# Moving the first loads and fills of two attention stages

**Trace summary.** The page is one execution under the profiler, slowest core; times in us unless marked ns, Lnnn a source line. Parts: engine busy times, 40 slices in busy tenths (PEclk is TensorE's granted clock), DMA queues, the critical chain, the costliest instruction groups (busy, mean ns, idle before and its releaser), DMA issues. The chain is left out here.

```text
span 3590.9 us, 103850 instructions
## 1 busy us (share of the span) xinstructions
PE 2949.3 (82%) x36990; PEld 2536.2 (71%) x36990; DVE 2525.7 (70%) x7510; ACT 1940.9 (54%) x4178; POOL 581.8 (16%) x721
## 2 busy tenths in 40 slices
PE   4439999999999996666637999999999999944298
PEld 3328999989999985444426888888888888733176
DVE  5558899989899892676746777778778777556311
ACT  1126777767777763323314667677677676622121
POOL 0133333333333230000021000000000000000123
PEclk8659999999999998767758999999999999966599
DMA  1132333333333222000011211111111112041570
GB/s 62 50 90 75 85 84 86 82 86 82 86 85 88 81 55 73 12 21 15 18 39 35 52 42 44 48 42 50 42 42 50 45 39 52 9 137 47 175 204 16
DMA packets 248622, 227.03 MB, mean 63 GB/s; under 512 B 82372, under 2 KB 241381, under 8 KB 247984
## 3 DMA queue, kind: packets, MB, share of 16 engines
q1 hardware_dynamic: 234784, 208.81, 21.2%
q0 software_dynamic: 13328, 11.56, 1.1%
HBM read 187.00 MB, written 33.42 MB: 61 GB/s over the span
## 5 line engine op out<-in xcount | busy, mean ns | idle before, releaser
L2034 DVE CUSTOM_DVE_ANT_0 xb_junk<-xb_ring,xb_mbias 128x372 bf16<-128x372 f32 (+2 forms) x1024 | 542.0, 572 | 193.3 <-PE xb_ring L1941 189.4
L1872 ACT ACTIVATE xb_P<-xb_sc 124x1024 f32<-124x1024 f32 (+1 forms) x416 | 405.1, 1022 | 215.7 <-PE xb_sc L1964 215.7
L879 PE MATMUL xa_acc<-xa_raw,xa_P 124*128 124x193 f32 x1664 | 315.6, 330 | 7.0 <-ACT xa_P L754 6.4
L1912 PE MATMUL xb_ring<-xb_whi,xb_xst 128*124 128x256 f32 (+1 forms) x1248 | 306.2, 296 | 6.2 <-issue 4.2
L1912 PE MATMUL xb_ring<-xb_xst,xb_whi 128*128 128x372 f32 (+2 forms) x768 | 261.5, 368 | 41.9 <-DVE xb_xst L2013 35.4
L1964 PE MATMUL xb_sc<-xb_qs,xb_kf 32*124 32x128 f32 x6656 | 280.5, 272 | 0.1
L879 PEld LDWEIGHTS xa_acc<-xa_raw,xa_P 124*128 124x128 f32 x1664 | 266.4, 189 | 18.4 <-ACT xa_P L754 12.0
L1941 PE MATMUL xb_ring<-xb_khi,xb_qhi 32*128 32x372 f32 (+2 forms) x1024 | 273.7, 439 | 4.8 <-DVE xb_maxes L2034 2.0
L1964 PEld LDWEIGHTS xb_sc<-xb_qs,xb_kf 32*124 32x124 f32 x6656 | 257.6, 182 | 0.3 <-issue 0.2
L1981 PE MATMUL xb_acc<-xb_P,xb_val 124*17 124x64 f32 x13312 | 243.8, 220 | 1.8 <-ACT xb_P L1872 1.2
L1912 PEld LDWEIGHTS xb_ring<-xb_whi,xb_xst 128*124 128x124 f32 (+1 forms) x1248 | 219.7, 185 | 32.5 <-issue 18.8
(11 more groups left out here) (432 smaller groups left out, 7744.7 us busy)
## 6 DMA issues: line engine op xcount, KB each, us to landing
xa_raw<-in_ctx SPq DMA_DIRECT2D x64, 279.0 KB
ex_w<-in_W SPq DMA_DIRECT2D x16, 1024.0 KB, 11.2
xa_raw<-in_ctx SPq DMA_DIRECT2D x32, 372.0 KB
xa_xTr<-in_ctxT SPq DMA_DIRECT2D x64, 186.0 KB
xb_raw<-in_ctxT SPq DMA_DIRECT2D x64, 186.0 KB, 2.9
xa_xTr<-in_ctxT SPq DMA_DIRECT2D x32, 248.0 KB, 2.7
xb_raw<-in_ctxT SPq DMA_DIRECT2D x32, 248.0 KB
xa_mask<-in_mask SPq DMA_DIRECT2D x32, 200.1 KB
```

What stands on the lines that cost most here:

```text
L879: i = nc.tensor.matmul(acc[:, o, :], w, raw[0:KEYS, t3, t, :], start=t == 0 and o == 0, stop=t == NKT - 1, skip_group_check=True)
L1872: nc.scalar.activation(P[0:w, pbuf(t, p), :].rearrange("p (r n) -> p r n", r=4), sc[0:w, :, half], ACT.Exp).then_inc(sem("exped"), 1)
L1912: i = nc.tensor.matmul(out, l, r, start=k == 0, stop=k == 4)
L2034: v.tensor_tensor_reduce(out=junk[:, k, 0:w], in0=ring[f % 3][:, 0:w], in1=mbias[:, p, k0:k0 + w], scale=1.0, scalar=-3.0e38, op0=ALU.add, ...
```

**Old kernel.**

- median of 3 runs: 3585.74 us (3584.31 to 3587.82)
- profiled execution: 3592.71 us, of it the span of the trace 3590.9 us
- busy, share of the span: PE 82%, PEld 71%, DVE 70%, ACT 54%, POOL 16%
- mean granted TensorE clock: 0.892 of full speed
- `lp` / `xa` head and batches / `gf` / `xb` on: 0 / 168 / 1397 / 1866 us

**Computes.**

```python
x = x + _L0_xattn_ref(ctx_768, _layernorm(x), mask_BxS2_bk0, ...)   # latents attend to context and to themselves, 4 heads of 64
x = x + _L0_attn_ref(_layernorm(x), ...)                            # gated linear attention
x = x + _L0_ffn_ref(_layernorm(x), ...)                             # quantized FFN with a convolution
x = x + _L1_xattn_ref(_layernorm(x), ctx_768, mask_BxS2_bf1, ...)   # latents attend to context, 16 heads of 16
x = x + _L1_attn_ref(_layernorm(x), ...)                            # Laplacian attention
x = x + _L1_ffn_ref(_layernorm(x), ...)                             # routed experts
```

```python
q = ln @ Wq.T
kv = jnp.concatenate([xn @ Wkv.T, ln @ Wlkv.T], axis=1)
k, v = (kv[..., :INNER], kv[..., INNER:])
qn = rmsnorm(q, qn_g) * SCALE
kn = rmsnorm(k, kn_g)
attn = jnp.einsum('bhid,bhjd->bhij', qn, kn)
attn = jnp.where(full_mask[:, None, None, :], attn, -jnp.finfo(attn.dtype).max)
out = jnp.einsum('bhij,bhjd->bhid', jax.nn.softmax(attn, axis=-1), v) ...
```

**Patch.** Latent stage: the buffers that its first loads and fills touch are allocated ahead of `lp` in a new class, `ContextAhead`. `lp` gets a POOL program that makes the fills, and in rounds 0, 1 and 2 SP loads, behind the tokens of the next round, the context and mask of batches 0, 1 and 2, in round 0 also the constants and batch 0's transposed context. SP's loop in `lp` is written out for that. Of each buffer only what no load writes is filled. The head of `xa` keeps the queries' loads (which need `lp`'s outputs) and the weights' folding; DVE sets the bias column first and scales after it, and ACT's and DVE's rounding of the weights moves from ahead of the table to the step `SE` of chunk 2 and the step `Y` of chunk 3 of batch 0, with PE's wait for it at the step `K`. `small_in` is split into `mask_in` and `queries_in`.

Wide stage: fills only what no load writes (`augk` is filled with ones whole, in one instruction in place of five), loads the mask first, then chunk 0 of the context, the queries, and the other chunks; the waits of ACT and DVE for all fills are narrowed.

```diff
+class ContextAhead:
...
+    def clear(self, pool):
+        nc, sem = self.nc, self.m.sem
+        nc.gpsimd.memset(self.raw[:, :, NKT - 1, :], 0.0)
+        nc.gpsimd.memset(self.xTr[:, :, self.S2:], 0.0)
+        nc.gpsimd.memset(self.mask8[:, :, self.S2:], 0).then_inc(sem("zeroed"), 1)
+        nc.gpsimd.memset(self.zero[:], 0.0)
...
+        nc.gpsimd.memset(self.qblk[:], 0.0)
+        nc.gpsimd.memset(self.vlat[:, :, :, 128:129], 1.0)
+        nc.gpsimd.memset(self.augk[:, :, 0:NKT * KEYS], 1.0)
...
+    def load_batch(self, sp, n):
+        if n == 0:
+            sp.wait_ge(self.m.sem("zeroed"), 1)
+            self.load_const(sp)
+            for c in range(4):
+                self.load_xT(sp, c, 0)
+        for c in range(4):
+            self.load_raw(sp, c, n, n)
+        self.load_mask(sp, n, n)
...
                     load(b, r + 1)
+                    if b.number == 1:
+                        ahead.load_batch(sp, r)
...
-            with sp.Fori(0, R - 1) as r:
-                in_turn(work, streams, r, True)
-            in_turn(work, streams, R - 1, False)
+            for r in range(R):
+                in_turn(work, streams, r, r < R - 1)
...
+        @block.gpsimd
+        def _(pool):
+            ahead.clear(pool)
```

In `xa` (SP, ACT, PE, DVE; the function also lost one level of indentation, which the context lines here don't show):

```diff
-            sp.wait_ge(sem("zeroed"), 1)
-            for c in range(4):
-                load_raw(c, 0, 0)
-                load_xT(c, 0)
-            load_small(0, 0)
+        load_queries(0, 0)
             sp.wait_ge(sem("wf"), 1)
...
-                for c in range(4):
-                    load_raw(c, n, n)
-                load_small(n, n)
+            load_queries(n, n)
...
-            act.wait_ge(sem("wk_in"), 16 * 7)
-            nc.scalar.activation(wh[:], wk[:, 0, :], ACT.Copy)
...
                 if kind == "SE":
+                if early(n, 1) and c == 2:
+                    act.wait_ge(sem("wk_in"), 16 * 7)
+                    nc.scalar.activation(wh[:], wk[:, 0, :], ACT.Copy)
...
-            pe.wait_ge(sem("wls"), 1)
...
                 if kind == "K":
+                if early(n, 1) and c == 0:
+                    pe.wait_ge(sem("wls"), 1)
...
                 if kind == "Y":
+                if early(n, 1) and c == 3:
+                    split_weights()
```

In `xb`:

```diff
-            for c in range(4):
+            sp.wait_ge(sem("padded"), 1)
+            load_mask(0)
+            load_ctx(0, 0)
+            sp.wait_ge(sem("zeroed"), 1)
+            load_queries(0)
+            for c in range(1, 4):
                 load_ctx(c, 0)
-            load_small(0)
...
-            act.wait_ge(sem("set"), 6)
...
-                    act.wait_ge(sem("small_in"), (n + 1) * 9 * 16)
+                    act.wait_ge(sem("mask_in"), (n + 1) * 16)
```

More of the change, by code:

```diff
@@ L203, in latent_projections @@
+def latent_projections(nc, consts, x, ln_g, ln_b, qn_g, kn_g, WqT, WlkvT, qT, klT, vl, ahead):
     N, D = x.shape
@@ L369, in _, with latent_cross_attention @@
                 b.chain.leave(R, PER)
[L374 to L379, removed]
+def latent_cross_attention(nc, ctx, m, ahead, ctx_x, qT, klT, vl, oT):
     NB, S2, DC = ctx_x.shape
@@ new lines, in latent_cross_attention @@
+    gcol = ahead.gcol
+    bcol = ahead.bcol
+    bwide = ahead.bwide
+    even = ahead.even
+    zero = ahead.zero
+    wf = m.sbuf("wf", [H + 1, 2, 512])
+    wk = m.sbuf("wk", [128, 3, 256])
+    wh = m.sbuf("wh", [128, 256], F32R)
+    wl = m.sbuf("wl", [128, 256], F32R)
+    whh = m.sbuf("whh", [128, 256], F32R)
+    wls = m.sbuf("wls", [96, 256], F32R)
+    bh = m.sbuf("bh", [128, 256], F32R)
+    ksb = m.sbuf("ksb", [128, 2, 4, 256])
+    ksq = m.sbuf("ksq", [128, 4, 256])
+    kss = m.sbuf("kss", [128, 2, 16])
@@ new lines, in latent_cross_attention @@
+    krn = m.sbuf("krn", [128, 2, 16])
+    ktmp = m.sbuf("ktmp", [128, 16])
+    khat = m.sbuf("khat", [128, 4, 256])
+    kT = m.sbuf("kT", [128, 2, 2, PAD])
+    kTr = m.sbuf("kTr", [128, 2, 2, 4 * KEYS], F32R)
+    klTr = m.sbuf("klTr", [128, 2, 2, L], F32R)
+    klf = m.sbuf("klf", [128, DEEP, 2, L])
+    qblk = ahead.qblk
+    qblkr = m.sbuf("qblkr", [128, 2, 2, 128], F32R)
+    vlat = ahead.vlat
+    mask8 = ahead.mask8
+    mbias = m.sbuf("mbias", [128, 2, PAD], BF16)
+    augk = ahead.augk
@@ new lines, in latent_cross_attention, with there, schedule, one @@
+    while len(FILLS) % len(ring):
+        FILLS.append(None)
+    PLACE = {f[0]: n for n, f in enumerate(FILLS) if f}
+    def there(n):
+        return not isinstance(n, int) or 0 <= n < NB
+    def schedule(engine_step, loop_engine, chain=None, per_round=0):
+        def one(n, s):
+            for kind, c in ROUNDS:
+                if kind in OF_B:
+                    if there(n):
+                        engine_step(kind, c, n, s % 6)
+                elif kind in OF_LAST:
+                    if there(n - 1):
+                        engine_step(kind, c, n - 1, (s + 5) % 6)
+                elif kind in OF_NEXT:
+                    if there(n + 2):
+                        engine_step(OF_NEXT[kind], c, n + 2, (s + 2) % 6)
+                elif there(n + 1):
+                    engine_step(kind, c, n + 1, (s + 1) % 6)
+        for n in (-2, -1, 0):
+            one(n, n + 6)
+        turns = (NB - 5) // STEADY
+        with loop_engine.Fori(0, turns) as i:
+            if chain:
+                chain.enter(i, per_round)
+            for k in range(STEADY):
+                one(i * STEADY + (1 + k), 1 + k)
+        if chain:
+            chain.leave(turns, per_round)
+        for n in range(1 + turns * STEADY, NB + 1):
+            one(n, n)
@@ new lines, in _, with split_weights @@
+    @block.vector
+    def _(dve):
+        v = nc.vector
+        chain = Chain(dve, sem("dve"))
+        dve.wait_ge(sem("const_in"), 64)
+        for h in range(2):
+            i = v.tensor_copy(bwide[:, h, H:H + 1], bcol[:, h:h + 1])
+        i.then_inc(sem("wide"), 1)
+        for h in range(2):
+            i = v.tensor_scalar(wf[0:H, h, :], w_raw[:, h, :], gcol[:, h:h + 1], None, ALU.mult)
+        i.then_inc(sem("gained"), 1)
+        dve.wait_ge(sem("bias_ps"), 1)
+        for h in range(2):
+            v.tensor_tensor(wf[0:H, h, :], wf[0:H, h, :], sc[1][0:H, :], ALU.subtract)
+        v.tensor_copy(wf[H:H + 1, 1, :], sc[0][H:H + 1, :]).then_inc(sem("wf"), 1)
+        def split_weights():
```

1060 lines of the change are left out of this document (506 added, 554 removed), and 14 rows, old and new, of the table ROUNDS.

**After the run.** The edit saved 1.5% of the run time.

The changed kernel took 3534.44 us (median of four runs, 3531.88 to 3535.35) beside 3586.78 us (four runs, 3584.31 to 3589.82) for the kernel before: ratio 0.9853, interval 0.9835 to 0.9870. The forecast of 3525 is 9 us too low: the time lies outside the likeliest case's own range of 3521 to 3531 and inside the range of 3515 to 3540. A second measurement on another occasion gave 3533.6 beside 3589.6 (ratio 0.9842, 0.9829 to 0.9856), a gain of 56 in place of the first 52. The profiled execution of the first took 3535.07 us, its span 3533.0.

A forecast was written before the change was run, and what follows sets the result against it. PE's gaps at the latent and wide stages' heads, then the waits behind the first, were taken as the bound; 36.5 + 6.5 + 17.4 = 60.4 us off the 3585.7 median gives 3525.3 us, range 3515 to 3540, likeliest case 0.58.

The forecast's parts named there:

- Loads in the projections, cost 0: Projections: eighteen DMAs in round 0 fit into 26.3 us, the six of rounds 1 and 2 easily; cost 0 to +5.
- The sum of shares (0.31 and 0.45): DMA shares in `lp` and the old latent head, together 0.76, so both were assumed to run side by side unslowed.
- the rival in which each round loses time to the loads: Projections: loads slow transfers or SP's queue overruns, 5 us in each of rounds 0 to 2; 3540 us, chance 0.07.
- Latent head, 36.5: Latent stage's start: first key projection at t+22.9 in place of t+59.6; gain 36.5 us, bounds 33 and 37.5.
- Batch 1's transposed context, 6.5: Latent stage: ACT's 9.58 us wait for this load goes; gain 6.5 us, between 0 and 9.6.
- Wide head, 17.4: Wide stage's start: mask count moves from 1891.50 to 1874.0 or 1874.1; gain 17.4 us, between 13 and 17.5.
- A plain shift: behind it PE runs without long gaps, and nothing later is tied to an absolute time.: Both attention stages: what a head costs only shifts later work, so the heads' timelines count, then waits behind the first.
- The weights remain the last: Latent head: folding, the seven DMAs and split still end last, K at t+27; 4 us less, 3529 us, chance 0.08.
- The wide mask late: Wide head: mask or context shares engines with weights, lands 4 us after 1874.0; gain 56.4, 3529 us, chance 0.07.
- The wait moves on: Latent stage: PE's 6 us are lost again in the next ACT, POOL and PE exchange; gain 54, 3532 us, chance 0.11.
- More than that: Full 9.6 us for batch 1 and nothing lost in the heads; gain 64 to 66, 3520 us, chance 0.07.
- slower than before: Projections: in-order SP holds outputs and later tokens behind the batches, so DVE misses tokens; 3590 us or more, chance 0.02.

The follow-up runs named there:

- weights-first run: Changed kernel with rounding and split of the key weights ahead of ACT's and DVE's tables again; 3534.98 us.
- wide part alone: Kernel before with only the wide stage's part of the change, projections and latent stage as before; 3575.23 us, ratio 0.9953.
- ledger: Table of gains per stretch between second profiles of the kernel before and the changed kernel, neither edited (3590.84 and 3533.60 us); sum 56.95 us.
- run with three batches at once: Changed kernel with all three batches loaded in round 0 of the projections, 30 DMAs in place of 18; 3546.39 us.
- run with the mask last: Changed kernel with the wide stage's mask and queries loaded behind all four context chunks, fills as changed; 3538.33 us.
- statistics first: Changed kernel with DVE folding the weights behind the statistics of chunk 0 of batch 0, not ahead of its table; 3532.2 us, ratio to before 0.9836.

**Why the prediction was right, and where its number was off.**

- **Loads in the projections, cost 0.** Right: the latent stage starts at 165.11 to 168.80 in eight profiles with all loads in the order of the change (mean 167.57) and at 165.88 to 168.05 in four without (mean 167.25). The sum of shares (0.31 and 0.45) that the forecast leaned on was hardly put to the test: the loads of round 0 fall mostly where nothing else moved (0.00 before, 0.46 now), those of rounds 1 and 2 where little did (57 to 75 us and 95 to 125 us: 0.10 and 0.09 before, 0.30 and 0.27 now), and where both meet most, from 40 to 60 us, the share rose from 0.31 to 0.40 only, with 0.3 us between the means, less than the scatter. The Trainium skill's rule that all DMAs share 16 engines (DMA: Bandwidth & Descriptors, "Issuing engines are not separate DMA queues") had carried the rival in which each round loses time to the loads. No run here shows what loads cost that meet transfers at a higher share.
- **Latent head, 36.5.** Measured 37.4 and 36.0 in two pairs; projection at 22.2 us after the start for 22.9. Inside, the scaling did not need the half microsecond added for it (1.53 us beside POOL's casts, over before PE wanted it), the statistics came 0.5 later than forecast, DVE's split took 2.15 us for the 3.3 of before. The weights' split is what the projection waits for, as forecast; moving it is worth 4 us, which the weights-first run shows.
- **Batch 1's transposed context, 6.5.** Measured 6.55 and 5.41. The argument was right and the price is that of the old head: with the short head, the late load costs 12.
- **Wide head, 17.4.** Measured 17.5 and 17.4, with the count at 7.57 us for 7.6 and the projection at 13.70 for 13.8.
- **"A plain shift: behind it PE runs without long gaps, and nothing later is tied to an absolute time."** This step failed. The first batch of the wide stage took 1.5 us more in the changed kernel, 3.2 with the wide part alone and nothing with a 1.5 us later start; the granted clock goes with it (0.72, 0.70 and 0.77 over that batch; before 0.77). The forecast had no term for that. Nor had it one for the latent stage's batches: from the first exponentials to the stage's end they take 1118.89 to 1120.89 us (mean 1120.06) in the eleven profiles with the new latent stage and 1117.92 to 1118.72 (mean 1118.24) in the three with the old one, 1.8 us more. The granted clock over the last 30 us of that stage is 0.85 to 0.91 in the eleven and 0.98 in the three; whether the clock or the added waits (which the forecast put at 0) make the difference was not tried. In the ledger all that lies outside the three heads' terms gives -1.9 us.
- **The baseline.** The sum was drawn from one profile whose projections, batch 0's loads and first batch were 4.8 us longer than those of the next, and carried to a median of 3585.7; over the later occasions the kernel before had medians of 3586.8 to 3592.3. Of the signs of being wrong that the prediction named, the last one came: heads as forecast and a total more than 5 us off. It put such a difference into the loops; about half of it was the baseline. Of the 8 us between 60.4 and the first 52.3, about 4 were the occasion (the second gave 56.0). Of the other 4.4, the ledger has 1.6 in the heads' terms and 1.9 in the stretches around them. The last 0.9 is what the ledger's two profiles gain beyond the medians. How much of the 4.4 is scatter stays open. The range of 3515 to 3540 held because it was wide: its lower end lies 6 us below what the bounds of its own terms give (3521).
- **The rivals.** "The weights remain the last" was near in kind (the split is last) but not in time (t+22.2, not t+27). "The wide mask late" did not come: ACT goes from its weights to the count without a wait. "The wait moves on" did not come as written: the way holds the whole gain up to the first exponentials, and the 1.8 us above, which are lost by the end of the stage, are less than a third of its 6. "More than that" and "slower than before" did not come; the run with three batches at once shows where the second begins, and that it is a buffer (`lp_vs`) that decides there and not the tokens.
- **A slip of reading.** The prediction gives slices 2 to 4 and 21 as the weak ones. In the earlier trace rows, counted from 1, they are 1 to 3 and 21; the stages that it names for them are right.

**What to carry to other kernels.**

Here a head that stands behind fills and loads could be priced from its own timeline to about a microsecond, each wait by what would be late next. What limited a queue that runs ahead was the next reuse of a buffer that the queue empties, not its next issue. Around such a shift, carry a few microseconds of allowance for stretches in which PE waits often, and take the baseline from two profiles before forecasting a difference of 2%.

**What the runs showed of the hardware that I had not expected.**

- **The same stage, 462.6 to 469.3 us.** Gated attention and FFN, untouched in all kernels, took 468.9, 468.8 and 468.7 us in the three profiles with the old latent stage, and 466.6, 466.65, 465.8, 463.1, 468.9, 466.8, 462.6, 465.8, 469.3, 467.0 and 468.7 in the eleven other profiles. PE's busy time in the same 1250 instructions goes with it, 267.25 us in the shortest and 273.89 in the longest (at most 274.64, in one of 468.8). The run with the mask last had it at 462.6 though its edit lies behind that stage.
- **The first batch of the wide stage has three lengths.** 37.2 to 37.4 us at a granted clock of 0.77 (four profiles), 38.5 to 38.8 at 0.72 to 0.76 (six), 40.4 to 40.5 at 0.70 or 0.71 (four). The mean alone doesn't part the groups (0.76 and 0.77), PE's busy time in the same 111 instructions does: 26.7 to 26.9, 27.9 to 28.9 and 30.2 to 30.3 us. From 6 to 14 us behind the first projection the clock is at its high level throughout in the four short ones (1.00) and falls back in all the others (0.62 to 0.79). The wide part alone and the weights-first run have the same wide stage as the changed kernel, counted from the same point (7.50 and 7.73 us for 7.57), and belong to the long group: what sets where the clock falls isn't in this stage alone, and was not tried beyond shifting the start.
- **DVE beside POOL.** Scaling half of the weights took 11.27 us beside POOL's fills, 11.18 in the second profile of before; two halves took 1.53 us beside POOL's casts and 0.87 with POOL idle. Long back-to-back fills held DVE up, the casts only by a third of a microsecond for each half. It isn't fills alone: with the statistics first, DVE's subtraction for `xa_xl` (128x496) took 1.85 us beside POOL's product with the mask, and 0.68 in the changed kernel with POOL idle.
- **Issue time on SP.** The mask's DMA took 4.06 us to issue behind the context loads in the projections and 0.43 at the front of the wide stage, but with the mask last there, behind eight context loads, only 0.59; a context load of the latent stage 2.4. What sets this was not tried.
